# Routing stage of a two-layer kernel: unread TensorE products, exponentials in a PSUM bank, another order on ScalarE, one normalised tile on VectorE

### Which function is being tuned?

```python
xn = _layernorm(x, axis=-1)                       # x: (8, 512, 256) float32
logits = jnp.einsum('bsd,ed->bse', xn, gate_w) + gate_b       # 32 experts
probs = jax.nn.softmax(logits, axis=-2)                       # over the 512 tokens
vals_t, idx_t = jax.lax.top_k(probs.transpose(0, 2, 1), 8)
...
merged = jnp.einsum('bked,bke->bed', tok, vals)               # tok: the picked rows of xn
```

### Which lines change?

Five edits, all in the routing. The tile `expd` is dropped from SBUF, and the exponentials go to partitions 32 to 63 of the bank whose partitions 0 to 31 hold the logits. From entry 2 on, TensorE makes two products of the unit matrix with itself before it turns x, and three with the gate's weights before the gate's own products; nothing reads them. ScalarE copies the logits of entry b + 1 ahead of its part of the weights. From entry 2 on, ScalarE normalises three of the four tiles of x, and VectorE the fourth, behind `weigh`.

```diff
+    expd = bL[E:2 * E, :]
...
+        def keep_busy(out, weights, count):
+            for i in range(count):
+                eng.matmul(out, weights, unit[:, :].unsqueeze(1).to_broadcast([P, NT, P]), start=True, stop=True)
+
         def turn_x(b):
             eng.wait_ge(lo_done.sem, lo_done.at(b - 2))
+            if b >= 2:
+                keep_busy(bT[b % 2][0][:, :], unit[:, :], 2)
             eng.wait_ge(xn_done.sem, xn_done.at(b))
...
             eng.wait_ge(logits_done.sem, logits_done.at(b - 1))
+            if b >= 2:
+                keep_busy(bL[0:E, :], gT_hi[:, 0, :], 3)
             start = True
...
-            for n in range(NT):
+            for n in range(NT if b < 2 else NT - 1):
                 eng.activation(xn[u][:, n, :], x[u][:, n, :], ACT.Identity, scale=rstd[:, u, n:n + 1],
                                bias=shift[:, u, n:n + 1]).then_inc(xn_done.sem, 1)
...
-            eng.activation(expd[:, :], logits[:, b % 2, :], ACT.Exp, bias=nmax[:, 0:1],
+            eng.activation(expd, logits[:, b % 2, :], ACT.Exp, bias=nmax[:, 0:1],
                            accum_out=den[:, 0:1]).then_inc(exp_done.sem, 1)
...
             if b + 2 < B:
                 norm(b + 2)
+            if b + 1 < B:
+                copy_logits(b + 1)
             if b < 6:
                 split_weights((1, 0, 2)[b // 2], b % 2)
...
-            if b + 1 < B:
-                copy_logits(b + 1)
             early(b, 1)
...
+        def norm_last(b):
+            u, n = b % SLOTS, NT - 1
+            eng.wait_ge(shift_done.sem, shift_done.at(b))
+            eng.wait_ge(pe_merged.sem, pe_merged.at(b - SLOTS))
+            eng.tensor_scalar(xn[u][:, n, :], x[u][:, n, :], rstd[:, u, n:n + 1], shift[:, u, n:n + 1], ALU.mult,
+                              ALU.add).then_inc(xn_done.sem, 1)
+
         def weigh(b):
...
-            eng.scalar_tensor_tensor(left[:, :], left[:, :], LOWEST / 2, expd[:, :],
+            eng.scalar_tensor_tensor(left[:, :], left[:, :], LOWEST / 2, expd,
                                      ALU.is_le, ALU.mult).then_inc(kept_done.sem, 1)
...
             weigh(b)
+            if b + 2 < B:
+                norm_last(b + 2)
```

More of the change, by code:

```diff
@@ L197, in routing_tiles @@
         ("nmax", [E, 1], F32),
-        ("expd", [E, T], F32),
         ("den", [E, 1], F32),
@@ L219, in route_tokens @@
     B, T, C, NT, KC, E, H, D = (g[k] for k in ("B", "T", "C", "NT", "KC", "E", "H", "D"))
-    ident, merged, half = g["ident"], g["merged"], g["half"]
+    ident, unit, merged, half = g["ident"], g["unit"], g["merged"], g["half"]
     xnT_hi_d, xnT_lo_d, pick_d = g["xnT_hi_d"], g["xnT_lo_d"], g["pick_d"]
@@ L229, in route_tokens @@
     x, xn = [tiles[f"x_in{u}"] for u in range(SLOTS)], [tiles[f"xn_{u}"] for u in range(SLOTS)]
-    logits, top8, left, nmax, expd, den, rden, pick, pickT = (tiles[k] for k in (
-        "logits", "top8", "left", "nmax", "expd", "den", "rden", "pick", "pickT"))
+    logits, top8, left, nmax, den, rden, pick, pickT = (tiles[k] for k in (
+        "logits", "top8", "left", "nmax", "den", "rden", "pick", "pickT"))
     raw_w, u_in, u_blk, u_sq, u_half, tmp, ss, slope, om, e0, l0, gk, qk_w, qaug32 = (tiles[k] for k in (
```

### What did one profiled run look like?

The page is one execution under the profiler, slowest core; times in us unless marked ns, Lnnn a source line. Parts: engine busy times, 40 slices in busy tenths (PEclk is TensorE's granted clock), DMA queues, the critical chain, the costliest instruction groups (busy, mean ns, idle before and its releaser), DMA issues. The chain is left out here.

```text
span 1327.7 us, 32264 instructions
## 1 busy us (share of the span) xinstructions
PE 1281.6 (97%) x11493; PEld 1068.5 (80%) x11493; DVE 1050.0 (79%) x3340; ACT 948.6 (71%) x2384; POOL 318.5 (24%) x694
## 2 busy tenths in 40 slices
PE   4799999999999999999999999999999789999999
PEld 3587788888878888888879788887978578888888
DVE  6968896989689689868986897798689757767673
ACT  5869895988589588858885986788598724444333
POOL 4533331322133222212331223133133100000000
PEclk9999999999999999999999999999999999999999
DMA  6552231323223232323323232233223222222100
GB/s 212 200 159 89 90 127 59 120 104 101 78 94 121 74 105 74 126 69 103 128 75 104 75 129 86 82 97 106 89 89 112 78 77 63 57 57 56 57 17 33
DMA packets 90831, 125.18 MB, mean 94 GB/s; under 512 B 8760, under 2 KB 77104, under 8 KB 90672
## 3 DMA queue, kind: packets, MB, share of 16 engines
q1 hardware_dynamic: 90352, 123.11, 28.6%
q10 hardware_dynamic: 320, 0.00, 0.0%
HBM read 103.69 MB, written 19.40 MB: 93 GB/s over the span
## 5 line engine op out<-in xcount | busy, mean ns | idle before, releaser
L1213 ACT ACTIVATE prob<-prob,low 128x512 f32<-128x512 f32 (+3 forms) x512 | 281.2, 552 | 107.1 <-DVE low L1376 107.1
L1376 DVE CUSTOM_DVE_ANT_0 prob<-at,mask 128x512 f32<-128x512 f32 (+3 forms) x512 | 219.7, 485 | 8.9 <-PE at L960 8.9
L947 PE MATMUL at<-w_hi,c_lo 128*128 128x386 f32 x512 | 187.9, 367 | 0.8 <-DVE area_raw L1321 0.8
L947 PE MATMUL at<-w_lo,c_hi 128*128 128x386 f32 x512 | 174.1, 340 | 0.0
L947 PE MATMUL at<-w_hi,c_hi 128*128 128x386 f32 x512 | 173.9, 340 | 0.0
L1389 DVE TENSOR_SCALAR prob<-prob,rec 128x512 f32<-128x512 f32 (+3 forms) x512 | 169.9, 395 | 4.5
L999 PE MATMUL at<-ident,prob 128*128 128x128 f32 x1280 | 165.9, 276 | 4.5 <-DVE low L1376 1.8
L1027 PE MATMUL at<-probT,v 128*32 128x512 f32 (+3 forms) x2048 | 152.7, 439 | 2.6 <-DVE probT L1399 2.6
L999 PEld LDWEIGHTS at<-ident,prob 128*128 128x128 f32 x1280 | 141.8, 140 | 14.8 <-issue 4.6
L1527 POOL TENSOR_TENSOR area_sq<-area_sq 128x512 f32<-128x512 f32 x64 | 82.3, 1287 | 249.7 <-ACT area_sq L1177 249.7
L1027 PEld LDWEIGHTS at<-probT,v 128*32 128x32 f32 x2048 | 60.7, 110 | 93.4 <-issue 82.5
(11 more groups left out here) (265 smaller groups left out, 3226.8 us busy)
## 6 DMA issues: line engine op xcount, KB each, us to landing
area_w<-in_L_ffn_w SPq DMA_DIRECT2D x65, 1024.0 KB, 5.6
bias<-in_L_ffn_w SPq DMA_DIRECT2D x160, 32.0 KB, 4.4
x_in<-in_L_attn_x SPq DMA_DIRECT2D x8, 512.0 KB, 5.5
xr<-in_L_attn_x SPq DMA_DIRECT2D x8, 512.0 KB, 4.7
eo_d<-hidT SPq DMA_DIRECT2D x32, 128.0 KB, 1.8
x_d<-xr SPq DMA_DIRECT2D x8, 512.0 KB, 2.8
area_raw<-x_d SPq DMA_DIRECT2D x8, 512.0 KB, 3.9
out<-area_raw SPq DMA_DIRECT2D x7, 512.0 KB, 3.0
```

The lines of the kernel that those rows point to most:

```text
L947: m = eng.matmul(bQ[n % 2][:, 0:W], a[:, (j // HP) % 2, k, n * P:(n + 1) * P], w[:, k, j % HP, :], start=start, stop=(k == KC - 1 and a is ...
L1213: eng.activation(sl, sl, ACT.Exp, scale=-1.0, bias=low[:, i:i + 1], accum_out=den[:, i:i + 1]).then_inc(exp_done.sem, 1)
L1376: eng.tensor_tensor_reduce(out=prob[s % 2][h][:, off[c]:off[c + 1]], in0=bC[i][:, at:at + (c + 1) * P], in1=mask[:, (NT - 1 - c) * P:T], s ...
```

### What were the times without the change?

| what | before |
|---|---|
| time, median of 3 runs (lowest to highest) | 1335.1 us (1330.59 to 1335.44) |
| profiled execution: its time, its span | 1329.41 us, 1327.7 us |
| whole span: PE, DVE, ACT, POOL busy | 97%, 79%, 71%, 24% |
| 30 to 60 us: DVE busy per 10 us | 9.64, 9.77, 9.71 us |
| 30 to 60 us: ACT busy per 10 us | 9.22, 9.03, 8.87 us |
| 30 to 60 us: PE busy per 10 us | 7.43, 7.98, 7.74 us |
| 60 to 70 us: PE busy, granted TensorE clock | 7.98 us, 0.83 |

### Did it help?

New time over old: 0.9964, so close to no change.

Over 20 executions of each kernel the time went from 1333.14 us (1329.44 to 1337.98) to 1326.97 us (1325.01 to 1330.65). The two medians lie 6.2 us apart. The ratio on record is 0.9964, with a 95% interval of 0.9953 to 0.9974, which stands for 4.8 us (3.5 to 6.3 us). (The 1335.1 us of before was a median of three.) The profiled execution took 1328.45 us, its span is 1326.7 us.

A forecast was written before the change was run, and what follows sets the result against it. VectorE's round was taken to set the pace from 30 to 60 us, and only an earlier start of attention to count. The terms, -0.8 + 1.0 - 0.7 = -0.5 us, gave 1334.5 us, within 1329.5 to 1337.5 us.

The forecast's parts named there:

- rounds of VectorE: VectorE's rounds in the routing: masked product not held, pick waits instead, fourth tile costs 0.41 us; 0.8 us saved.
- round 5: End of the routing: VectorE's key columns held until GpSimd's last subtraction ends, which comes later; 1 us lost.
- the clock: TensorE's gap before the last gate: products there may hold the clock up, worth up to 1.5 us, even odds: 0.7 us.

### Why was the prediction wrong?

It said 1334.5 us, no change to be told, from three terms: rounds of VectorE shorter by 0.8 us in all, 1.0 us lost in round 5, and 0.7 us back from the clock. The time was 1326.97 us, below the range's 1329.5; the ratio of 0.9964 (0.9953 to 0.9974) stands for 4.8 us, and the two medians lie 6.2 us apart. The baseline explains a part of the distance: over 20 runs the kernel before took 1333.14 us, not 1335.1.

**The main cause.** The unread products on TensorE kept its clock up through the routing: from 30 to 70 us it was 1.00 in each of the five profiled kernels that had them, and in none of the three that had not. Put into the kernel before alone, they gave a ratio of 0.9981 (0.9969 to 0.9993), 2.5 us. Taken out of the changed kernel alone, they left nothing of its gain that can be told: 1331.22 us, ratio 0.9990 (0.9973 to 1.0007). The median of the runs' mean clocks was 0.993 to 0.995 in the kernels that had them and 0.987 to 0.9915 in those that had not.

VectorE's shorter rounds gained nothing that can be told without them. In the changed kernel without them the rounds stayed short (6.34 us against 6.8), but the granted clock was 0.89, 0.94 and 0.66 in the three stretches from 40 to 70 us, GpSimd held one of VectorE's last short operations for 2.12 us, and attention's first projection came no earlier than in the kernel before (65.0 us against 64.8). With the exponentials in PSUM alone, the clock was 0.50 from 30 to 40 us and the ratio 0.9998 (0.9981 to 1.0015). The exponentials in PSUM and the unread products together gave 0.9972 (0.9959 to 0.9985), and the first projection at 63.8 us instead of 65.0 with the unread products alone. That the shorter rounds add something is seen in these traces; in the time it isn't told, as the intervals overlap. Which of the unread products matter, the two ahead of the turning of x or the three ahead of the gate, was not tried.

The Trainium skill (TensorE: Matmul & The Clock Gate, Part 1: The HAM clock gate) has the array at 1.2 GHz unless its own activity releases 2.4 GHz. The runs agree on the two levels: the gate's products, TensorE's six that make an entry's logits, came 0.43 us apart at the granted clock of 0.50, behind a gap of 2.28 us, and 0.23 us apart at 1.00, where unread products had filled the gap. A gap alone didn't settle it: in the kernel before, the last gate ran 0.23 us a product behind a gap of 2.02 us, and the clock fell only at the projections behind it.

**The step that failed: the clock, priced as one gap at even odds (0.7 us).** Products in the gap before the last gate were to save up to 1.5 us there. That much was about right in the traces: with them alone, the turning of q (a later step of attention) came 1.4 us earlier, 77.4 us against 78.8. Over all executions they were worth 2.5 us alone (0.9 to 4.1 us), and 3.5 us from the changed kernel with and without them (0.9964 and 0.9990). What was missed is that the clock is at stake in each round. With the exponentials in PSUM alone, TensorE was idle for 2.22 us ahead of a gate, the clock fell in that gap and stayed at 0.50 to 40 us; TensorE became the pace, and one round took 9.64 us. Nor did the one profiled execution of the kernel before show it, at a mean clock of 0.994: 35 later executions lay between 0.983 and 0.994, with times from 1337.76 to 1329.32 us. That the slower ones lost their time in the routing isn't shown, as none of them was profiled.

**Round 5, the wrong sign.** The reasoning: the logits' copy moves ahead of ScalarE's weights and waits for three more products, GpSimd's last subtraction comes later, and the key columns of VectorE (short operations that attention's first projection waits for) wait for its end; 1.0 us lost. The delay came (ScalarE idle for 1.50 us before the copy), but VectorE reached its key columns at 57.22 us, 1.2 us before the subtraction began, and was done 0.1 us before it; a hold of 1.94 us went away. From round 4's moments to the first projection the changed kernel took 1.0 us less, not 1.0 us more. With the order put back alone the subtraction began at 56.92 us and held VectorE for 2.30 us at the fourth tile, and this stretch took 1.0 us longer; the time's interval (0.9961 to 0.9990) doesn't tell that apart. The margin is thin: without the unread products VectorE came 0.4 us later and its last short operation was held for 2.12 us.

**The rounds, right in kind and too small.** The masked product (the VectorE operation that reads the exponentials) went from 1.70 us to 0.68, the pick behind it became the one that is held, and the fourth tile cost 0.33 us from its start to the next operation's. But of the four rounds between the moments at 24.07 and 49.92 us, the subtraction held the pick by more than a few hundredths only in the last (0.88 us instead of 0.47). The four rounds took 25.85 us instead of 27.38, 1.5 us less and not 0.8: 0.22 us in the last, 0.36 to 0.48 us in each of the others. The third of a microsecond per round for the tile bought nothing that could be measured: with it back on ScalarE alone the ratio was 0.9950 (0.9931 to 0.9968).

**Where the sum stands.** In the profiled executions, the turning of q came 3.9 us earlier: 0.1 before round 0's moments, 1.5 in the four rounds, 1.0 up to the first projection and 1.3 in the projections at the full clock. Of this 1.4 us went back at once: the clock fell behind 70 us (0.71 against 0.93), and the first scores of attention came 2.5 us earlier. From there to the end another 1.5 us went in stretches that the change doesn't touch. The clock fell there at other places: to 0.83 from 1030 to 1040 us, where before it fell to 0.83 from 1050 to 1060, and to 0.66 against 0.83 from 1080 to 1090. So the profiled executions end 1.0 us apart, and the 20 executions of each kernel 4.8 us by the ratio. How much of it is won at which place in executions that weren't profiled stays open.

### What carries over to other kernels?

Where TensorE isn't the pace but its products sit in the loop that sets it, look at the clock of each stretch and at the gap ahead of each burst before you shorten another engine's round: the shortening can be lost to the clock, as it was here, and a few unread products in the gap may be what keeps it. Judge by many executions, as one trace shows one draw of the clock. Where VectorE meets GpSimd, ask for each operation which of its inputs lie in SBUF, and which of the two engines comes first.

### What did the runs show of the hardware?

- An operation of VectorE on 16 elements per partition took 2.12 us, where it began 0.08 us behind a subtraction of GpSimd's of 2.18 us; the same operation took 0.18 us with GpSimd still. The subtraction took 2.18 to 2.23 us in every round, held operations beside it or not.
- Held were a masked product with two SBUF inputs, a pick (one SBUF input, 0.47 us free, up to 2.48 us held, where the profile puts the subtraction's start 0.02 us behind the pick's) and the scaling of a tile (0.40 us free, 2.30 us held). Not held were the same product with one input in PSUM (0.68 us) and the subtraction of a high half from PSUM (two in 1.27 to 1.29 us beside GpSimd).
- An unread product costs TensorE 0.23 us at the full clock; five per entry come to 1.15 us of work in TensorE's round, and no round of VectorE in the kernel before grew by it (four rounds in 27.44 us against 27.38).
- In the kernel before with the exponentials in PSUM alone, the granted clock was 0.50 from 30 to 40 us and 0.79 to 0.87 in the three stretches behind. Attention's first projection came at 69.2 us instead of 64.8, although VectorE's first two rounds were shorter; a hold of 2.48 us by GpSimd is in that too.
